# Half norms, group order and W1 products of a hybrid Mamba, attention and feed-forward kernel put in another order

## The chip, the core and the metric

The kernel runs on one core of one Trainium2 chip. The metric is the device time of one execution in microseconds (us); the time given for a kernel is the median of its runs. TensorE has the matrix products, VectorE (DVE) and GpSimd (POOL) the elementwise work, ScalarE (ACT) the activations and most copies out of PSUM, SyncE (SP) the DMAs. Each engine works through its own list in the order written; a semaphore wait at the head of a list holds everything behind it.

## The reference

The input x is 2 batches of 1024 tokens of 128 features, float32. Four blocks follow each other, each as x = x + block(layernorm(x)):

```python
x = x + mamba(layernorm(x))      # projections, convolution, scan over 16 states, gate, W_out
x = x + ffn(layernorm(x))
x = x + attention(layernorm(x))  # softmax over the query axis
x = x + ffn(layernorm(x))

def ffn(x):
    hidden = x @ W1 + b1                                  # 128 -> 512
    imag = w_imag * sin(phases + hidden * 0.1)
    q = hidden + (cos(phases) * w_real + sin(phases) * w_imag) * imag * 0.1
    return relu(q) @ W2 + b2                              # 512 -> 128
```

## The kernel before, in words

**Stages.** Batch 0's scan; a first feed-forward block (`ffn((0, 1))`, batch 0's first feed-forward); batch 1's scan, with batch 0's attention woven into it; a second feed-forward block (`ffn((2, 3, 4, 5))`); batch 1's attention; a last block (`ffn((6, 7))`). The order on every engine is written out by hand.

**Halves and groups.** A half is 512 tokens of a batch. `HALVES` lists the twelve layer norms of a half: norm2 is the one ahead of the first feed-forward, norm3 ahead of the attention, norm4 ahead of the second feed-forward. `GROUPS` are those with a feed-forward behind them (norm2, norm4), numbered 0 to 7. A half's norm goes: `half_norm` on DVE (lines 840, 844, 825: statistics, their aggregate, the variance with its constant), `root` on POOL (455), `normalise` on POOL (467, into xn) or `half_normalise` on DVE (854), `half_turn` on TensorE (1237, four transposes), `half_turned` on ACT (582, the copy into xnT). Before the change half 6 is (norm4, batch 0, second half) and half 7 is (norm2, batch 1, second half). Half 8 and 9 are norm3 of batch 1's two halves, half 10 and 11 their norm4. Batch 1's attention needs halves 8 and 9, and half 9 needs the feed-forward of (norm2, batch 1, second half).

**A unit.** A group has four units, one for each 128 of the 512 hidden features; the second block has units 8 to 23. A unit goes: `up` (TensorE 1351, the W1 product into one of three PSUM banks `UP`), turns (ACT 682), whole turns (ACT 687), minus (DVE 1009), sine (ACT 691), quantum (DVE 1017), relu (DVE 1023), `down` (TensorE 1363, the W2 products into one of two banks `SUM`). Behind a group's last unit `add_out` (DVE 1030) adds it to x. In the loops of `ffn` pass n does turns of unit n, sine and quantum of unit n-1, and `aside(n)` puts foreign work in between. `late` names passes in which the sine of unit n-1 stands ahead of the asides.

**Other names.** `gate` (DVE 979) multiplies the scan's sums by z, `project_y` (TensorE 1341) is W_out, `add_mamba` (DVE 991) its addition to x. `qkv` (1390, 1395) are the attention's projections and `qkv_copies` ACT's copies of them. In the attention a key tile goes: `scores` (1401), `row_max` (DVE 1055), `probabilities` (ACT 714), `turn_probs` (1412), the copies of pT (ACT 721 and DVE 1195), `p_v` (1421), `add_attention` (DVE 1069). `add_b2` (POOL 516) adds the bias b2 to x.

Of the kernel before, what the change touches and what calls it, by code (L numbers as in the profile page):

```python
# [21 lines left out]
TILES = SEQ // P  # L22
# [26 lines left out]
UP, SUM = (2, 1, 4), (0, 3)  # L49
# [7 lines left out]
def convolved(k, h):  # L57
# [47 lines left out]
          ("norm4", 0, 1), ("norm2", 1, 1), ("norm3", 1, 0), ("norm3", 1, 1), ("norm4", 1, 0), ("norm4", 1, 1)]  # L105
# [40 lines left out]
FIRST, DONE = {}, {}  # L146
BANK, BEFORE = [], []
for _s, _b, _n in SIDE_USES:
    FIRST[_s, _b] = len(BANK)
    for _i in range(_n):  # L150

        _bank = SIDE + 2 if (_s, _b) == ("out", 2) else SIDE + (BANK[-1] - SIDE + 1) % 3 if BANK else SIDE
        BEFORE.append(len(BANK) - BANK[::-1].index(_bank) if _bank in BANK else 0)
        BANK.append(_bank)
    DONE[_s, _b] = len(BANK)


def build(nc, hidden, norm_w, w_in, conv_w, w_x, w_dt, b_dt, a_log, d_param, w_out,
          w_q, w_k, w_v, w1, b1, phases, q_real, q_imag, w2, b2, out):
    with ExitStack() as ctx:  # L160
# [277 lines left out]
        def _(pool):  # L438
# [107 lines left out]
            for m in range(2 * NST):  # L546
                products(NCH + m // NST, m % NST // NPT, m % NPT)
                if m == 26:
                    normalise(4)
            normalise(5)  # L550
            for g_, following in ((2, ()), (3, (6,)), (4, (7,)), (5, (8, 9, 10)), (6, (11,)), (7, ())):
                add_b2(g_)
                for i in following:
                    normalise(i)
# [3 lines left out]
        def _(act):  # L558
# [12 lines left out]
            def copy_out(use, dsts, bias=None, func=None, uses=1):  # L571

                for t, dst in enumerate(dsts):
                    w = FIRST[use] + t
# [12 lines left out]
            def half_turned(i):  # L587
                _, b, h = HALVES[i]

                copy_out(("half", i), [xT_of(b)[:, cols(h)]], uses=2 if i == 1 else 1)  # L590
# [84 lines left out]
            def ffn(groups, aside):  # L675

                units = [FC * g_ + f for g_ in groups for f in range(FC)]
                late = (2, 4) if groups[0] < 6 else ()
# [26 lines left out]

            def qkv_copies(b, h):
                copy_out(("qkv", (b, h)), [qT(b)[:, cols(h)], kT(b)[:, cols(h)], flat(vt[:, h * HT:(h + 1) * HT, :])])
# [71 lines left out]
            half_turned(4)  # L779

            def aside(n):
                if n == 4:
                    half_turned(5)
                elif n == 5:
                    mamba_out(2 * NCH - 1)
                elif n == 7:
                    half_turned(6)
                elif n == 11:
# [15 lines left out]
            pT_copy(2 * TILES - 2, 0, 4, None, 2)  # L804
            silu_sin_tables()
            pT_copy(2 * TILES - 1, 1, 4, None, 2)
            half_turned(10)
# [8 lines left out]
        def _(dve):  # L816
# [164 lines left out]
            def add_mamba(q):  # L981
# [3 lines left out]
                if q == 1:  # L985
# [8 lines left out]
            def half_normalise(i):  # L994

                _, b, h = HALVES[i]
                root_known(ROOTS_FIRST + i)
                dve.wait_ge(side_filled, turned_out(i))
                normalise(b, xn, rstd, h * HT, (h + 1) * HT, xn_ready, HT)

            def ffn(groups, aside):
# [34 lines left out]
                late = (2, 4) if groups[0] < 6 else ()  # L1036
                for n in range(n_units + 4):
# [12 lines left out]
                    if n >= 4 and units[n - 4] % FC == FC - 1:  # L1050
                        add_out(units[n - 4] // FC)
# [96 lines left out]
            for m in range(2 * NST):  # L1148
# [6 lines left out]
                if m == 26:  # L1155
                    half_norm(4)
                if m == 29:
# [21 lines left out]
            def aside(n, j):  # L1179
                if (n, j) == (1, 1):  # L1180
                    gate(2 * NCH - 1)
                elif (n, j) == (4, 0):
                    dve.wait_ge(attn_added, TILES)
                elif (n, j) == (5, 3):
                    add_mamba(2 * NCH - 1)
# [3 lines left out]
            half_norm(9)  # L1189
# [16 lines left out]
            dve.wait_ge(attn_added, TILES + HT)  # L1206
            half_norm(10)
            turned(2 * TILES - 2, 0)
            add_attention(2 * TILES - 2, 0, 6)
            turned(2 * TILES - 1, 1)  # L1210
            add_attention(2 * TILES - 1, 1, 7)
# [3 lines left out]
            def aside(n, j):  # L1215
                norm_aside(11, 0, n, j)
            ffn((6, 7), aside)
# [3 lines left out]
        def _(pe):  # L1221
# [131 lines left out]
            def ffn(groups, aside, gated=0):  # L1353
# [3 lines left out]
                def down(U):  # L1357
                    g_, f = U // FC, U % FC
                    pe.wait_ge(act_ready, U + 1)
# [199 lines left out]
```

## Time and profile before

| | us |
|---|---|
| median of 3 runs | 475.15 (474.95 to 475.79) |
| the profiled execution | 473.61 |
| its span, first to last instruction | 471.8 |
| from the scan's last sums to the end of the second block's last W2 products (341.0 to 393.7) | 52.7 |
| from there to batch 1's first exponential (407.10) | 13.4 |
| attention, first exponential to the turn of key tile 6 (434.70) | 27.6 |
| from there to the last addition's end (469.03) | 34.3 |

Over the span TensorE is busy 80%, DVE 80%, ACT 54% and POOL 55%. The share is an average over stages; what a stage waits for is read in that stage.

### The profile page before, as it was taken

How to read it: one execution, taken by the hardware profiler on the slowest of the kernel's cores; microseconds unless marked ns; L12 is line 12 of the kernel's file. 1: busy time of each engine (PE TensorE's matmuls, PEld its weight loads, DVE VectorE, ACT ScalarE, POOL GpSimd, SP SyncE). 2: the span in 40 equal slices, each digit the busy share in tenths (PEclk: the TensorE clock that was granted, in tenths of full speed). 3: DMA queues.
4: the chain of work that ended last, by engine and by line, in shares of the span. 5: the costliest groups of instructions: out<-in, count | busy, mean ns of one | idle time of the engine just before them, and what ended most of it. 6: DMA issues, size and time to landing. Idle time of an engine off the chain costs nothing. (4 is left out here: it accounts for less than half of the span.)

```text
span 471.8 us, 4867 instructions
## 1 busy us (share of the span) xinstructions
PE 378.1 (80%) x1392; PEld 215.9 (46%) x1392; DVE 379.5 (80%) x645; ACT 254.9 (54%) x443; POOL 258.3 (55%) x259
## 2 busy tenths in 40 slices
PE   1959987979595985749989959998968887799785
PEld 1324343423251435425445425653636665577564
DVE  5989989979778989597899997999964983456465
ACT  2266697533557565635655633554565774344563
POOL 4828848856568665266577954778653605000430
PEclk9979989998898799777999998998998998999987
DMA  6235424330023151001122250000000000000001
GB/s 186 63 116 157 136 75 153 134 133 1 0 94 134 44 142 44 0 1 47 44 89 77 76 117 1 1 1 0 1 1 0 24 0 23 1 1 1 0 1 45
DMA packets 18027, 25.54 MB, mean 54 GB/s; under 512 B 2192, under 2 KB 7120, under 8 KB 18000
## 3 DMA queue, kind: packets, MB, share of 16 engines
q1 hardware_dynamic: 18000, 25.23, 17.1%
q8 instruction: 11, 0.18, 0.1%
q14 instruction: 16, 0.13, 0.1%
HBM read 23.92 MB, written 1.31 MB: 53 GB/s over the span
## 5 line engine op out<-in xcount | busy, mean ns | idle before, releaser
L504 POOL TENSOR_TENSOR prod<-hs,c_all 128x512 f32<-128x512 f32 x128 | 164.1, 1304 | 88.1 <-DVE hs L960 64.6
L1302 PE MATMUL ps<-prod,ident 128*128 128x512 f32 x256 | 130.9, 635 | 6.7 <-DVE y L979 6.2
L660 ACT ACTIVATE ps<-delta,a_sb 128x512 f32<-128x512 f32 x128 | 87.8, 691 | 73.5 <-DVE hs L960 70.6
L960 DVE TENSOR_TENSOR_SCAN hs<-ps,state,dbu 128x512 f32<-128x512 f32 x64 | 78.3, 1264 | 4.6 <-issue 3.0
L943 DVE TENSOR_TENSOR dbu<-ps,du 128x512 f32<-128x512 f32 x112 | 72.1, 678 | 10.6 <-PE ps L1296 10.3
L960 DVE TENSOR_TENSOR_SCAN hs<-ps,dbu 128x512 f32<-128x512 f32 x64 | 74.4, 1203 | 3.3 <-issue 2.6
L1302 PEld LDWEIGHTS ps<-prod,ident 128*128 128x128 f32 x256 | 50.7, 201 | 55.5 <-issue 37.9
L455 POOL TENSOR_TENSOR rstd<-var_eps,minus_half 128x4 f32<-128x4 f32 (+1 forms) x15 | 16.6, 1104 | 99.1 <-DVE var_eps L825 94.5
L1296 PE MATMUL ps<-b,bsel 96*128 96x512 bf16 x64 | 26.5, 414 | 37.4 <-DVE dbu L943 34.5
L1363 PE MATMUL ps<-w_sb,u 128*128 128x128 f32 x256 | 39.4, 303 | 15.3 <-DVE u L1023 15.2
L1363 PEld LDWEIGHTS ps<-w_sb,u 128*128 128x128 f32 x256 | 35.6, 211 | 26.5 <-DVE u L1023 21.9
L1351 PE MATMUL ps<-xnT,w_sb 128*128 128x512 f32 x64 | 37.9, 694 | 9.5 <-ACT xnT L582 4.2
L1017 DVE SCALAR_TENSOR_TENSOR u<-delta,coef,ps 128x512 f32<-128x512 f32 x32 | 23.8, 745 | 17.0 <-ACT delta L691 16.5
L1421 PEld LDWEIGHTS ps<-ebuf,delta 128*128 128x128 f32 x256 | 30.9, 192 | 8.6 <-issue 8.6
L1296 PEld LDWEIGHTS ps<-b,bsel 96*128 96x128 bf16 x64 | 6.3, 99 | 61.4 <-DVE dbu L943 54.2
L1009 DVE SCALAR_TENSOR_TENSOR s2buf<-s2buf,sbuf_ 128x512 f32<-128x512 f32 x32 | 24.6, 769 | 11.0 <-ACT s2buf L687 10.9
L1055 DVE TENSOR_REDUCE mx<-ps 128x1 f32<-128x1024 f32 x16 | 19.4, 1214 | 17.4 <-PE ps L1401 17.4
L1421 PE MATMUL ps<-ebuf,delta 128*128 128x128 f32 x256 | 31.3, 275 | 2.0 <-issue 2.0
L1261 PE MATMUL ps<-xnT,wconv 128*128 128x512 f32 x64 | 32.2, 635 | 0.7 <-ACT xnT L582 0.7
L1401 PE MATMUL ps<-du 128*128 128x512 f32 x64 | 31.2, 612 | 0.7 <-ACT du L582 0.7
L714 ACT ACTIVATE zs<-ps,negm 128x1024 f32<-128x1024 f32 x16 | 17.8, 1116 | 24.6 <-DVE negm L1057 24.6
L682 ACT ACTIVATE sbuf_<-ps,b_turns 128x512 f32<-128x512 f32 x32 | 21.7, 679 | 13.0 <-PE ps L1351 12.9
(123 smaller groups left out, 515.7 us busy)
## 6 DMA issues: line engine op xcount, KB each, us to landing
c_all<-bc_scratch SPq DMA_DIRECT2D x32, 512.0 KB, 3.7
b_rows<-bc_scratch SPq DMA_DIRECT2D x4, 1024.0 KB, 8.3
out_dram<-x_tok SPq DMA_DIRECT2D x4, 256.0 KB, 2.3
x_tok<-ttn_a_hidden_states_dram SPq DMA_DIRECT2D x2, 256.0 KB, 3.1
hs<-in_L_attn_a_conv_w_dram SPq DMA_DIRECT2D x1, 512.0 KB, 4.7
x_tok<-ttn_a_hidden_states_dram SPq DMA_DIRECT2D x1, 512.0 KB, 3.9
w_sb<-in_L_ffn_W_dram SPq DMA_DIRECT2D x2, 256.0 KB, 3.8
win_sb<-in_L_attn_a_W_in_dram SPq DMA_DIRECT2D x1, 256.0 KB, 3.7
```

The source lines that it names most:

```text
L504: g.tensor_tensor(prod[:, sl, :], hs[:, sl, :], c_row, ALU.mult).then_inc(prod_ready, 1)
L660: s.activation(ps[:, DA + h, :], delta[:, b, h, c * CH:(c + 1) * CH], ACT.Exp, scale=a_sb[:, h, bass.ds(i * NPT + r, 1)]).then_inc(dA_read ...
L943: v_.tensor_tensor(dbu[:, (2 * r + h) % SLOTS, :], ps[:, BB, :], du[:, b, h, c * CH:(c + 1) * CH], ALU.mult)\
L960: v_.tensor_tensor_scan(hs[:, sl, :], ps[:, DA + h, :], dbu[:, sl, :], initial, ALU.mult, ALU.add)\
L1009: v_.scalar_tensor_tensor(part[:, sl, :], whole[:, sl, :], ROUND, turn[:, sl, :], ALU.subtract, ALU.subtract)\
L1261: ins = mm(ps[:, bank, :], wconv_v[:, tap, h, :], xnT[:, b, tap + c * CH:tap + (c + 1) * CH], start=(tap == 0), stop=(tap == KCONV - 1))
L1296: mm(ps[:, BB, :], flat(bsel[:, bass.ds(i * NPT + r, 1), :]), b3[:, b, c * CH:(c + 1) * CH], start=True, stop=True).then_inc(B_ready, 1)
L1302: mm(ps[:, YY + h, :], ident[:, :], prod[:, (2 * r + h) % SLOTS, :], start=is0(i) and r == 0, stop=True, skip_group_check=True).then_inc(y ...
L1351: mm(ps[:, UP[(U - first) % 3], :], w1_v[:, U % FC, :], xT_of(b)[:, cols(h)], start=True, stop=True).then_inc(hid_in_psum, 1)
L1363: ins = mm(ps[:, SUM[g_ % 2], i * D:(i + 1) * D], act_sb[:, U % SLOTS, i * P:(i + 1) * P], w2_sb[:, f, :], start=(f == 0 and i == 0), stop ...
L1401: ins = mm(ps[:, bank + t, :], kt, qT(b)[:, t * CH:(t + 1) * CH], start=True, stop=True)
L1421: ins = mm(ps[:, bank, 0:D], pT[:, par, i, :], vt[:, i, :], start=(i == 0), stop=(i == TILES - 1))
```

## The change

- Banks: the W1 products of a block use banks 2, 1, 0 and the W2 sums 3, 4 (before 2, 1, 4 and 0, 3). So the first two W1 products of a block need not wait for the gate, which reads banks 3 and 4; the first W2 product does.
- Halves 6 and 7 change places: the second block does (norm4, batch 0), (norm2, batch 1), (norm2, batch 1, second half), (norm4, batch 0, second half).
- Halves 4 and 5 are normed at states 23 and 28 of batch 1's scan (before 26 and 29) and both are turned inside the scan; before, half 5 was turned inside the second block.
- Halves 6, 9 and 11 are normalised on DVE instead of POOL.
- Gate, W_out product and addition of batch 1's second half: gate at the end of pass 1 (before in the middle of it), product in pass 2 (before 4), addition at the end of pass 2 (before 5), read from PSUM without ACT's copy.
- Half 9's norm, and batch 1's first q, k and v, move into the second block's last passes.
- `add_out` follows its unit by 2 passes instead of 4, in the second and last block.
- Attention's end: half 10's statistics and variance behind key tiles 4 and 5; its turn ahead of the turn of key tile 7; the next block's first W1 product ahead of the last `p_v`.

The core of the diff:

```diff
-UP, SUM = (2, 1, 4), (0, 3)
+UP, SUM = (2, 1, 0), (3, 4)
@@ HALVES
-          ("norm4", 0, 1), ("norm2", 1, 1), ("norm3", 1, 0), ("norm3", 1, 1), ("norm4", 1, 0), ("norm4", 1, 1)]
+          ("norm2", 1, 1), ("norm4", 0, 1), ("norm3", 1, 0), ("norm3", 1, 1), ("norm4", 1, 0), ("norm4", 1, 1)]
@@ POOL, in and behind batch 1's scan
-                if m == 26:
+                if m == 23:
                     normalise(4)
-            normalise(5)
-            for g_, following in ((2, ()), (3, (6,)), (4, (7,)), (5, (8, 9, 10)), (6, (11,)), (7, ())):
+                elif m == 25:
+                    add_b2(2)
+                elif m == 28:
+                    normalise(5)
+            add_b2(3)
+            root(ROOTS_FIRST + 6)
+            add_b2(4)
+            normalise(7)
...
@@ ACT, second block
-                elif n == 18:
+                elif n == 13:
                     half_turned(8)
+                elif n in (15, 16, 17):
+                    qkv_copy(1, 0, n - 15)
+                if n == 17:
+                    half_turned(9)
             ffn((2, 3, 4, 5), aside)
             exp_tables()
-            qkv_copies(1, 0)
-            half_turned(9)
@@ DVE, second block
+                elif (n, j) == (2, 3):
+                    add_mamba(2 * NCH - 1)
+                    half_norm(6)
+                elif (n, j) == (3, 3):
+                    half_normalise(6)
+                elif (n, j) == (14, 0):
+                    half_norm(9)
+                elif (n, j) == (15, 1):
+                    half_normalise(9)
-                for i, turn0 in ((6, 4), (7, 7), (8, 15)):
+                for i, turn0 in ((7, 6), (8, 10)):
@@ DVE, attention
-            dve.wait_ge(attn_added, TILES + HT)
-            half_norm(10)
+                    if J == TILES + HT:
+                        dve.wait_ge(attn_added, TILES + HT)
+                        half_norm(10, (0,))
+                    elif J == TILES + HT + 1:
+                        half_norm(10, (1, 2))
@@ TensorE, second block and attention
+                elif (n, j) == (12, 0):
                     half_turn(8)
+                elif (n, j) == (14, 2):
+                    qkv(1, 0)
+                elif (n, j) == (16, 0):
+                    half_turn(9)
...
-                if j == TILES - 1:
-                    pe.wait_ge(attn_added, TILES + j)
+                elif j == TILES - 2:
                     half_turn(10)
+                    turn_probs(TILES + j + 1, 1, 4, True)
+                else:
+                    up(6 * FC, 6 * FC)
```

What this does to the order, at three places. First TensorE at the end of the second block, from the turn of half 8; `w1_sb` is `up`, `w2_sb` is `down` (four products a unit), `wq_sb`, `wk_sb`, `wv_sb` the projections, `ident,xn` a half's turn, `ps<-du` the scores. Before:

```order
L1351 MATMUL ps<-xnT,w1_sb 128x512
L1363 MATMUL ps<-w2_sb,u 128x128 x16
L1237 MATMUL ps<-ident,xn 128x128 x4
L1390 MATMUL ps<-xnT,wq_sb 128x512
L1390 MATMUL ps<-xnT,wk_sb 128x512
L1395 MATMUL ps<-wv_sb,xnT 128x128 x4
L1401 MATMUL ps<-du 128x512 x2
L1237 MATMUL ps<-ident,xn 128x128 x4
```

and after:

```order
L1267 MATMUL ps<-ident,xn 128x128 x4
L1381 MATMUL ps<-xnT,w1_sb 128x512
L1395 MATMUL ps<-w2_sb,u 128x128 x4
L1381 MATMUL ps<-xnT,w1_sb 128x512
L1395 MATMUL ps<-w2_sb,u 128x128 x8
L1415 MATMUL ps<-xnT,wq_sb 128x512
L1415 MATMUL ps<-xnT,wk_sb 128x512
L1420 MATMUL ps<-wv_sb,xnT 128x128 x4
L1395 MATMUL ps<-w2_sb,u 128x128 x4
L1267 MATMUL ps<-ident,xn 128x128 x4
L1395 MATMUL ps<-w2_sb,u 128x128 x4
L1426 MATMUL ps<-du 128x512 x2
```

Half 8's turn and its projections moved ahead of units 22 and 23, with the W2 products of unit 21 just ahead of them, and half 9's turn ahead of those of unit 23.

Second ACT at the same place, after the change: `sbuf_` is turns, `delta` sine, `s2buf` whole turns, `xnT` a half's copy, `du` and `ebuf` the copies of q, k and v; the three lines that begin with the copy to `du` are pass 15.

```order
L593 COPY xnT<-ps 128x512
L693 ACTIVATE sbuf_<-ps,b1_turns 128x512
L702 ACTIVATE delta<-s2buf 128x512
L698 ACTIVATE s2buf<-sbuf_,to_whole 128x512
L693 ACTIVATE sbuf_<-ps,b1_turns 128x512
L702 ACTIVATE delta<-s2buf 128x512
L698 ACTIVATE s2buf<-sbuf_,to_whole 128x512
L593 COPY du<-ps 128x512
L693 ACTIVATE sbuf_<-ps,b1_turns 128x512
L702 ACTIVATE delta<-s2buf 128x512
L698 ACTIVATE s2buf<-sbuf_,to_whole 128x512
```

Before, the copies to `du` and `ebuf` stood behind the whole block; now q's copy stands ahead of unit 23's turns and unit 22's sine.

Third TensorE at the end of batch 1's attention, from the turn of key tile 6 (`ident,zs` is `turn_probs`, `ebuf,delta` is `p_v`). Before:

```order
L1412 MATMUL ps<-ident,zs 128x128 x8
L1421 MATMUL ps<-ebuf,delta 128x128 x8
L1412 MATMUL ps<-ident,zs 128x128 x8
L1237 MATMUL ps<-ident,xn 128x128 x4
L1421 MATMUL ps<-ebuf,delta 128x128 x8
L1351 MATMUL ps<-xnT,w1_sb 128x512 x4
```

and after:

```order
L1437 MATMUL ps<-ident,zs 128x128 x8
L1267 MATMUL ps<-ident,xn 128x128 x4
L1437 MATMUL ps<-ident,zs 128x128 x8
L1446 MATMUL ps<-ebuf,delta 128x128 x8
L1381 MATMUL ps<-xnT,w1_sb 128x512
L1446 MATMUL ps<-ebuf,delta 128x128 x8
L1381 MATMUL ps<-xnT,w1_sb 128x512 x3
```

Half 10's turn moved from behind key tile 7's turn and key tile 6's `p_v` to ahead of both.

## Rows read from the trace of the kernel before

**Rows 1.** Stretches: busy us (count) of PE, PEld, DVE, ACT, POOL; clock; DMA.

```profile
341.00:394.50 53.50, 42.35 (x199) 31.09 (x197) 38.33 (x85) 33.16 (x53) 22.17 (x34) 0.94 0.04 11
407.10:434.70 27.60, 26.29 (x168) 20.58 (x169) 14.58 (x29) 11.32 (x22) 0.00 (x0) 1.00 0.01 1
```

**Rows 2.** Timeline, one undisturbed unit: start, duration, engine, line, names, idle before.

```profile
383.04 0.75 DVE L1017 SCALAR_TENSOR_TENSOR u<-delta,coef,ps 128x512 f32<-128x512 f32 x1 [0.30 <-ACT delta L691]
383.70 0.68 DVE L1009 SCALAR_TENSOR_TENSOR s2buf<-s2buf,sbuf_ 128x512 f32<-128x512 f32 x1
384.30 0.48 DVE L1023 TENSOR_SCALAR u<-u,b_sb 128x512 f32<-128x512 f32 x1
384.42 0.63 ACT L691 ACTIVATE delta<-s2buf 128x512 f32<-128x512 f32 x1 [0.23 <-DVE s2buf L1009]
385.08 0.75 DVE L1017 SCALAR_TENSOR_TENSOR u<-delta,coef,ps 128x512 f32<-128x512 f32 x1 [0.30 <-ACT delta L691]
```

**Rows 3.** Timeline, front of the second block.

```profile
345.39 0.75 DVE L1017 SCALAR_TENSOR_TENSOR u<-delta,coef,ps 128x512 f32<-128x512 f32 x1 [1.83 <-ACT delta L691]
...
354.88 0.72 DVE L1017 SCALAR_TENSOR_TENSOR u<-delta,coef,ps 128x512 f32<-128x512 f32 x1
...
356.10 1.06 PE L1237 MATMUL ps<-ident,xn 128*128 128x128 f32 x4
...
359.85 1.95 PE L1341 MATMUL ps<-wout_sb,y 128*128 128x128 f32 x16
...
363.56 0.75 DVE L1017 SCALAR_TENSOR_TENSOR u<-delta,coef,ps 128x512 f32<-128x512 f32 x1 [2.12 <-ACT delta L691]
```

**Rows 4.** Timeline, from unit 23's quantum to the attention's first exponential.

```profile
390.30 0.75 DVE L1017 SCALAR_TENSOR_TENSOR u<-delta,coef,ps 128x512 f32<-128x512 f32 x1
...
391.62 2.08 PE L1363 MATMUL ps<-w_sb,u 128*128 128x128 f32 x8 [0.82 <-DVE u L1023]
...
395.23 1.12 PE L1390 MATMUL ps<-xnT,wq_sb 128*128 128x512 f32 x2 [0.68 <-ACT xnT L582]
...
402.85 1.98 PE L1401 MATMUL ps<-du 128*128 128x512 f32 x4 [0.68 <-ACT du L582]
...
407.10 1.12 ACT L714 ACTIVATE zs<-ps,negm 128x1024 f32<-128x1024 f32 x1
```

**Rows 5.** Timeline, end of batch 1's attention.

```profile
434.97 0.35 DVE L1069 SCALAR_TENSOR_TENSOR x_tok<-ps,rinv,x_tok 128x128 f32<-128x128 f32 x1 [0.44 <-PE ps L1421]
...
436.62 0.17 DVE L825 TENSOR_SCALAR var_eps<-mv 128x4 f32<-128x4 f32 x1
...
438.54 1.74 POOL L467 TENSOR_SCALAR xn<-x_tok,rstd,shift 128x128 f32<-128x128 f32 x4
...
440.38 0.63 PE L1237 MATMUL ps<-ident,xn 128*128 128x128 f32 x4
...
443.35 0.35 DVE L1069 SCALAR_TENSOR_TENSOR x_tok<-ps,rinv,x_tok 128x128 f32<-128x128 f32 x1 [2.16 <-PE ps L1421]
```

**Rows 6.** Timeline, a half's norm on DVE inside the scan, and what follows it.

```profile
319.98 0.85 DVE L840 BATCH_NORM_STATS2 stats<-x_tok 128x6 f32<-128x128 f32 x4
...
321.46 0.34 DVE L1069 SCALAR_TENSOR_TENSOR x_tok<-ps,rinv,x_tok 128x128 f32<-128x128 f32 x1
```

**Rows 7.** Timeline, first block: POOL and DVE over the same stretch.

```profile
183.39 2.79 POOL L528 TENSOR_TENSOR du<-delta,u 128x1024 f32<-128x1024 f32 x1
183.90 2.57 DVE L1023 TENSOR_SCALAR u<-u,b_sb 128x512 f32<-128x512 f32 x1
...
186.40 1.10 DVE L854 TENSOR_SCALAR xn<-x_tok,mv,rstd 128x128 f32<-128x128 f32 x4
```

**Rows 8.** TensorE: clock of a stretch (0.50 stands last but two), and two starts after idling.

```profile
354.20:357.10 2.90, 2.87 (x12) 2.53 (x12) 2.18 (x10) 0.25 (x1) 0.00 (x0) 0.50 0.00 0
...
354.23 2.08 PE L1363 MATMUL ps<-w_sb,u 128*128 128x128 f32 x8 [2.04 <-DVE u L1023]
...
447.92 1.25 PE L1351 MATMUL ps<-xnT,w_sb 128*128 128x512 f32 x2 [1.99 <-DVE u L1017]
```

More of the change, by code:

```diff
@@ L146 @@
 FIRST, DONE = {}, {}
+FIXED = {("out", 2): SIDE + 2, ("half", 4): SIDE + 2, ("half", 10): DA}
 BANK, BEFORE = [], []
@@ L588, in half_turned @@
                 _, b, h = HALVES[i]
-                copy_out(("half", i), [xT_of(b)[:, cols(h)]], uses=2 if i == 1 else 1)
+                copy_out(("half", i), [xT_of(b)[:, cols(h)]], uses=2 if i in (1, 6) else 1)
             def step(name, k, *args):
@@ L704, in ffn, with qkv_copy @@
                         silu_sin_tables()
+            def qkv_copy(b, h, j):
+                dst = (qT(b)[:, cols(h)], kT(b)[:, cols(h)], flat(vt[:, h * HT:(h + 1) * HT, :]))[j]
+                copy_out(("qkv", (b, h)), [dst], first=j)
             def qkv_copies(b, h):
-                copy_out(("qkv", (b, h)), [qT(b)[:, cols(h)], kT(b)[:, cols(h)], flat(vt[:, h * HT:(h + 1) * HT, :])])
+                for j in range(3):
+                    qkv_copy(b, h, j)
             def probabilities(J, par, bank, reuse):
@@ L1035, in ffn @@
                 n_units = len(units)
-                late = (2, 4) if groups[0] < 6 else ()
-                for n in range(n_units + 4):
+                late = ((4,), (), (1,), ())[groups[0] % 4] if groups[0] < 6 else ()
+                lag = 4 if groups[0] == 0 else 2
+                for n in range(n_units + lag):
                     aside(n, 0)
@@ L1049, in ffn @@
                     aside(n, 3)
-                    if n >= 4 and units[n - 4] % FC == FC - 1:
-                        add_out(units[n - 4] // FC)
+                    if n >= lag and units[n - lag] % FC == FC - 1:
+                        add_out(units[n - lag] // FC)
             def row_max(J, par, bank):
@@ L1205, in _ @@
                     add_attention(J, par, 6 + par)
-            dve.wait_ge(attn_added, TILES + HT)
-            half_norm(10)
[L1208 to L1211, printed above, removed]
+                    if J == TILES + HT:
[3 more added lines that the diff above has]
+                        half_norm(10, (1, 2))
+            for par in range(2):
+                turned(2 * TILES - 2 + par, par)
+            for par in range(2):
+                add_attention(2 * TILES - 2 + par, par, 6 + par)
             dve.wait_ge(attn_added, 2 * TILES)
@@ L1359, in down @@
                     pe.wait_ge(act_ready, U + 1)
+                    if U == units[0] and gated:
+                        pe.wait_ge(y2_ready, gated)
                     if f == 0 and g_ >= 2:
@@ L1472, in _ @@
                     project_y(NCH)
+                elif m == 27:
+                    pe.wait_ge(attn_added, 6)
+                    half_turn(4)
                 J = key_tile_at(m, 1)
@@ L1475, in _ @@
                     if m > PROJECT:
-                        pe.wait_ge(side_copied, DONE["out", NCH])
+                        pe.wait_ge(side_copied, DONE[("half", 4) if m > 27 else ("out", NCH)])
                     p_v(J - 1, 0, SIDE + 2, 1)
```

109 lines of the change are left out of this document (53 added, 56 removed).

## The prediction

> **What bounds the kernel now.** I read the table of stretches first [rows 1]: in the second feed-forward block no engine is busy for more than 42 of 53.5 us and the clock is 0.94, in batch 1's attention TensorE is busy for 26.3 of 27.6 us at full clock. So the attention's middle goes by TensorE's own work, which the change leaves alone, and the block goes by a chain. The timeline shows that chain in a quiet unit [rows 2]: from quantum to minus 0.66 us, to the sine 0.72 (relu stands 0.60 behind minus and ends before the next quantum), to the next quantum 0.66; 2.04 us a unit, and VectorE has 0.3 us to spare in it. The chain of waits is broken in three places. Between unit 11's quantum and unit 12's lie 8.7 us [rows 3], because half 5 is turned only there and W_out's product (1.95 us) is queued with it. From unit 23's quantum to the attention's first exponential lie 16.8 us [rows 4], in which half 8 and 9 are projected with nothing beside them. At the end half 10 and 11 are normed between the last key tiles [rows 5]. The change goes at all three, so I follow the new order hop by hop, in positions on the clock of the profile before.
>
> **First block.** The third W1 product now stands ahead of the scan's last Y sums and delays the gate by about 0.9 us; the relu of unit 1 (0.48) goes from ahead of Mamba's addition to behind it. That leaves about **+0.3** (0 to 0.9).
>
> **End of the scan.** VectorE does the same work at other states, 1.48 us a half's norm [rows 6]. ScalarE's copy of half 4 now waits, ahead of state 28's decay, for a turn that TensorE does in state 27; with TensorE at full clock I estimate that the scan ends **0.15** later (0 to 2.0, the upper end being the same work at half clock).
>
> **Second block, front.** Unit 8 starts early, but the gate still needs the last sums, now with another W1 product ahead of them: gate at 346.5 (before 346.1, where quantum 8 ends [rows 3]), done 347.7. Quantum 9, minus 10 and relu 9 end at 349.4. VectorE then waits for W_out: unit 8's W2 products, one W1 product (about 1 us each, they wait for the gate and for quantum 9), then 1.95 us of W_out [rows 3]: 351.6. Addition 0.7, half 6's norm 1.45: quantum 10 at 353.75. Behind relu 10 half 6 is normalised on VectorE, 1.02 net [rows 7]: quantum 11 at 356.55, 1.7 later than before. Minus 12 then meets POOL's addition of b2. How such a meeting goes is seen in the first block [rows 7]: a relu, 0.48 us otherwise, took 2.57 and ended 0.29 behind POOL's instruction. I take 0.6. Quantum 12 at 359.2; before 363.56: **-4.3**.
>
> The Trainium skill (GPSIMD Engine Reference, Key points) says that POOL shares its SBUF interfaces with VectorE and contends with VectorE's instructions of two SBUF inputs or in a two-port mode. By that rule the three normalisations that leave POOL would also free VectorE of meetings, by an estimate at most three times 0.5 us, 1.5 us off the sum; no row here shows such a meeting priced, and the sum takes nothing for it.
>
> **Units 12 to 19** carry what they carried, in another order: quantum 19 at 376.5, 4.4 us ahead of before (unit 20's would be 378.6 against 383.04 [rows 2]).
>
> **Half 8's turn.** Its norm stands behind quantum 17 (372.1); the variance is there 1.7 us later. From a variance to the turn lie 3.8 us undisturbed (436.62 to 440.38 [rows 5]); beside VectorE's work I take 4.3. The turn, 0.65, is at 378.1 ahead of W1 and W2 products, and ScalarE holds its copy of it ahead of unit 21's turns and unit 20's sine: quantum 20 at 380.6 instead of 378.6, **+2.0** (1.4 to 2.7).
>
> **Half 9's norm** (1.45) and the sum's addition (0.65) then stand ahead of quantum 21, which before had them elsewhere: 384.4; before 385.08 [rows 2]. **+1.7.**
>
> **The new wait.** In pass 15 ScalarE's first instruction is the copy of q. q stands on TensorE behind unit 21's W2 products, these wait for relu 21, which ends 386.15. Behind the copy are unit 23's turns and unit 22's sine, and VectorE waits for that sine. TensorE has then idled since 383.4, 2.8 us. After 2.04 us of idling it came back at clock 0.50, 1.2 GHz, and eight W2 records took 2.08 us; after 1.99 us two W1 records took 1.25, full speed [rows 8]. So I take half clock: W2 1.9, q 1.85 (1.12 at full clock [rows 4]), copy 0.55, turns 0.55, sine 0.65: quantum 22 at 391.65. That is 7.25 us for a unit instead of 2.04 (5.45 at full clock). Half 9's normalisation on VectorE, in front of minus 23, adds 1.0: quantum 23 at 394.7; before 390.30: **+4.4**.
>
> **Hand-off.** Behind it relu 22's and 23's W2 products with half 9's turn between them, after another 2.65 us of idling, so again at half clock: TensorE is free at 398.45 (396.85 at full clock). First halves of the scores 1.75, q of half 9 1.0, its copy 0.6: second halves at 401.85; from there to the first exponential it was 4.25 us [rows 4]: 406.1, before 407.10. So the projections of half 8 that are hidden now (5.4 us of the 16.8) pay for the 4.4 us and leave **-1.0**, the scan's 0.15 in it.
>
> **Attention's end.** Key tile 5's addition ends at 435.3; aggregate and variance of half 10 now follow it alone, so its turn can come at 439.4 instead of 440.38 [rows 5]. But TensorE now has key tile 7's turn and both last `p_v` queued behind that turn, and it is idle from 435.74: 3.7 us. At half clock: turn 0.9, key tile 7's turn 1.75, `p_v` 2.3, a W1 product 0.85, `p_v` 1.95: the last addition at 447.0 instead of 443.35 [rows 5], +3.65 (+2.1 at full clock). Of that the last block gives back some 1.15, an estimate (0 to 2): half 11 is normalised on VectorE without POOL's hops, against one meeting with b2's addition. **+2.5.**
>
> **Sum:** 0.3 - 1.0 + 2.5 = +1.8. The profiled execution took 473.61 (471.8 of span and 1.8 around it), so 475.4; the median of the runs is 1.54 higher: **476.95**. A measurement can tell about 0.2%, 0.95 us, from no change.
>
> **Rivals.**
> - *TensorE keeps its clock.* If it stays at 2.4 GHz through the three idle stretches, unit 22 wins 1.8, the hand-off 1.6, the tail 1.6, so -3.2: 471.9, faster. For it: a start at full speed after 1.99 us. Against: half speed after 2.04, and these are 2.65 to 3.7 us. It decides from the point where two of the three hold. Chance 0.22.
> - *The copy of q doesn't wait*, because relu 21 comes earlier than I read or half 9's norm is hidden: unit 22 keeps its 2.04 us, -5.2: 471.75. Against it stands the order of both engines. 0.12.
> - *One of the three idle stretches stays at full clock*, -1.6 to -1.8: 475.2, no difference. 0.23.
> - *ScalarE is held in the scan*: if TensorE does state 27 at half clock, its copy of half 4 comes 2 us later and the scan with it: 478.9. TensorE has under 1 us of idling ahead of it there. 0.07.
>
> **How the numbers follow.** The forecast (slower by 1.8 us) has 0.36; its own range, from the bounds above, is 475.9 to 479.0. Slower: 0.36 and 0.07, 0.43. Same: 0.23. Faster: 0.22 and 0.12, 0.34. The range for 8 in 10 reaches down to 471.5, where both faster rivals still lie, and up to 479.5 for the held scan.
>
> **What the profile will show.** Right: unit 12's quantum some 4 us earlier against the scan's end; a copy to `du` on ScalarE with some 5 us of idling ahead of it, then a quantum 7 us behind the one before; W2 records of 2 us around it; TensorE idle 3.7 us ahead of half 10's turn; last addition of the attention some 12 us behind the turn of key tile 6 (8.65 before). Wrong: if those two waits are shorter than 2 us, or if no W2 group near them takes 2 us. Were the 8.7 us of the front to stay, the whole would be slower by 4 us more.

## The result, and the profile after

The changed kernel takes 479.72 us, median of 4 runs (478.21 to 481.95); the kernel before, beside it, 475.05 (471.43 to 475.79). The ratio is 1.0096, with a 95% interval of 1.0057 to 1.0135: slower by 4.7 us, where 1.8 were forecast. The execution profiled took 481.95, the longest of the four, so its length as a whole isn't set against that of the profile before; its parts are. To have a second profile of each, both kernels were run again later, unaltered:

> The changed kernel once more, unaltered, so that its parts can be read in a second execution and its time stands beside the others on one chip. By the first comparison 479.7 to 480.4. If the clock decides the tail, this execution's part from key tile 6's turn to the last addition lies anywhere from 10.8 us (full clock after the wait for half 10) to 13.7 (half clock), while the copy of q waits its 6 to 7 us again.

It took 480.05 us (ratio 1.0097, 1.0058 to 1.0136).

> The kernel before once more, unaltered, for a second execution of it with a profile. If the slow start of the attention belongs to the change (a wait 0.3 us longer ahead of key tile 0's turn), the first exponential to the last addition takes 36.2 to 36.5 us here again and the last block 25.7. If the first profile of the kernel before was a lucky one, its attention starts at half clock here too, 38 us, and the 2 us are no part of the loss. Time 475.0 to 475.9.

It took 475.52 us (ratio 1.0016, 0.9990 to 1.0043). The four profiles, cut at the same instructions, read from the timelines:

| part, us | before, 1st and 2nd | after, 1st and 2nd | forecast |
|---|---|---|---|
| start to the end of batch 0's scan | 171.5, 175.2 | 174.0, 172.5 | |
| first block | 33.4, 33.7 | 34.0, 34.0 | +0.3 |
| batch 1's scan | 136.3, 136.4 | 137.1, 137.1 | +0.15 |
| from there to the attention's first exponential | 65.9, 66.0 | 64.8, 64.8 | -1.15 |
| from there to key tile 6's turn | 27.6, 27.6 | 29.6, 29.4 | 0 |
| from there to the last addition of the attention | 8.65, 8.65 | 10.8, 10.9 | +3.65 |
| from there to the end of the last block's last addition | 25.7, 25.7 | 27.1, 27.1 | -1.15 |

The first row is work that the change doesn't touch, and there the executions differ by up to 3.7 us; behind it two executions of one kernel agree within 0.3 us in every part. So the parts are compared from there: from the end of batch 0's scan on it is 297.5 and 298.0 before, 303.4 and 303.3 after.

**The new wait.** The timeline of the changed kernel in the second block, from unit 21's W2 products to the first exponential, which answers to [rows 4]:

```profile
391.64 2.08 PE L1395 MATMUL ps<-w_sb,u 128*128 128x128 f32 x8 [2.69 <-DVE u L1041]
393.50 1.55 PE L1415 MATMUL ps<-xnT,wq_sb 128*128 128x512 f32 x2
...
395.10 0.58 ACT L593 COPY du<-ps 128x512 f32<-128x512 f32 x1 [6.48 <-PE ps L1415]
...
396.16 0.63 ACT L702 ACTIVATE delta<-s2buf 128x512 f32<-128x512 f32 x1
...
396.82 0.75 DVE L1035 SCALAR_TENSOR_TENSOR u<-delta,coef,ps 128x512 f32<-128x512 f32 x1 [5.24 <-ACT delta L702]
...
399.65 1.16 PE L1395 MATMUL ps<-w_sb,u 128*128 128x128 f32 x8 [2.84 <-DVE u L1041]
...
409.89 1.12 ACT L730 ACTIVATE zs<-ps,negm 128x1024 f32<-128x1024 f32 x1
```

ScalarE idles 6.48 us ahead of the copy of q (to `du`); it is released by q, which follows the W2 products of relu 21 at 2.08 us, half clock. Unit 22's quantum, at 396.82, stands 7.0 us behind unit 21's (forecast 7.25). The W2 products behind the next wait, of 2.84 us, took 1.16, full clock, where half was forecast. The first exponential comes 1.1 us earlier against the scan's end than before.

The front, which answers to [rows 3]: W_out's product and quantum 12 in the changed kernel's timeline.

```profile
347.00 0.75 DVE L1035 SCALAR_TENSOR_TENSOR u<-delta,coef,ps 128x512 f32<-128x512 f32 x1 [0.70 <-ACT delta L702]
...
353.63 1.95 PE L1371 MATMUL ps<-wout_sb,y 128*128 128x128 f32 x16
...
363.25 0.75 DVE L1035 SCALAR_TENSOR_TENSOR u<-delta,coef,ps 128x512 f32<-128x512 f32 x1 [0.30 <-ACT delta L702]
```

Its scan ended 3.9 us later on its clock than in the profile before, so quantum 12, at nearly the same position, is 4.2 us earlier against the scan's end.

**The attention's start.** Of the kernel before (second profile) and of the changed one, the stretch ahead of TensorE's wait, key tile 0's turn with the wait ahead of it (from the timeline), and the stretch from that turn on. Columns of the stretches as in [rows 1]; the clock stands last but two.

```profile
407.60:410.70 3.10, 3.10 (x14) 1.77 (x12) 2.47 (x3) 0.59 (x1) 0.00 (x0) 1.00 0.00 0
...
412.59 1.06 PE L1412 MATMUL ps<-ident,zs 128*128 128x128 f32 x8 [1.83 <-issue]
...
412.60:415.60 3.00, 3.00 (x16) 2.04 (x17) 0.95 (x3) 1.47 (x3) 0.00 (x0) 1.00 0.03 5
```

```profile
406.50:409.60 3.10, 2.87 (x13) 1.62 (x11) 2.67 (x4) 0.78 (x2) 0.00 (x0) 1.00 0.00 0
...
411.51 1.83 PE L1437 MATMUL ps<-ident,zs 128*128 128x128 f32 x8 [2.14 <-ACT zs L730]
...
411.50:414.50 3.00, 2.99 (x10) 2.30 (x11) 0.76 (x2) 1.28 (x3) 0.00 (x0) 0.52 0.02 5
```

The same products stand just ahead of the wait in both; TensorE idles for 1.83 us before and for 2.14 after (1.99 in the second profile). Before, it comes back at clock 1.00; after, at 0.52, and does 10 records in 3 us instead of 16. To key tile 6's turn that makes 1.8 to 2.0 us which the prediction doesn't have: it took the attention's middle to be left alone.

**The attention's end.** The changed kernel's timeline from key tile 6's turn to the last addition, which answers to [rows 5]:

```profile
439.47 1.04 PE L1437 MATMUL ps<-ident,zs 128*128 128x128 f32 x8
...
440.42 0.17 DVE L842 TENSOR_SCALAR var_eps<-mv 128x4 f32<-128x4 f32 x1
...
442.33 1.73 POOL L468 TENSOR_SCALAR xn<-x_tok,rstd,shift 128x128 f32<-128x128 f32 x4
444.12 0.66 PE L1267 MATMUL ps<-ident,xn 128*128 128x128 f32 x4 [3.61 <-POOL xn L468]
...
444.62 1.04 PE L1437 MATMUL ps<-ident,zs 128*128 128x128 f32 x8
...
450.31 0.35 DVE L1088 SCALAR_TENSOR_TENSOR x_tok<-ps,rinv,x_tok 128x128 f32<-128x128 f32 x1 [2.41 <-PE ps L1446]
```

The wait is there (3.61 us; forecast 3.7), with key tile 7's turn and both last `p_v` behind it. Here TensorE came back at full clock, and the last addition stands 10.84 us behind key tile 6's turn.

**The last block.** The changed kernel's timeline around half 11:

```profile
453.99 1.11 DVE L871 TENSOR_SCALAR xn<-x_tok,mv,rstd 128x128 f32<-128x128 f32 x4
...
455.18 1.65 POOL L517 TENSOR_TENSOR x_tok<-x_tok,b_sb 128x512 f32<-128x512 f32 x1 [1.37 <-DVE xn L871]
455.62 1.49 DVE L1041 TENSOR_SCALAR u<-u,b_sb 128x512 f32<-128x512 f32 x1
...
457.16 2.08 PE L1395 MATMUL ps<-w_sb,u 128*128 128x128 f32 x8 [1.79 <-DVE u L1041]
...
459.03 1.06 PE L1267 MATMUL ps<-ident,xn 128*128 128x128 f32 x4
...
460.13 0.59 ACT L593 COPY xnT<-ps 128x512 f32<-128x512 f32 x1 [3.15 <-PE ps L1267]
...
461.86 0.75 DVE L1035 SCALAR_TENSOR_TENSOR u<-delta,coef,ps 128x512 f32<-128x512 f32 x1 [3.09 <-ACT delta L702]
```

Half 11 is normalised by 455.1, but its turn stands on TensorE behind unit 24's W2 products. These wait for relu 24, which comes late (the normalisation, 1.11, is ahead of minus 25) and takes 1.49 instead of the 0.48 of an undisturbed one [rows 2], because it meets POOL's addition of b2, as the relu of [rows 7] met POOL's product. Then both run at half clock, ScalarE waits 3.15 us for the turn, and VectorE 3.09 for the sine behind it. The block takes 1.4 us longer than before; 1.15 less were forecast.

**The scan.** Mamba's addition of batch 1's first half, on VectorE, and POOL's products of the same time, first in the kernel before, then in the changed one:

```profile
310.17 2.94 POOL L504 TENSOR_TENSOR prod<-hs,c_all 128x512 f32<-128x512 f32 x2 [1.35 <-PE ps L1302]
311.13 0.85 DVE L991 TENSOR_TENSOR x_tok<-y,x_tok 128x512 f32<-128x512 f32 x1
```

```profile
315.36 2.94 POOL L505 TENSOR_TENSOR prod<-hs,c_all 128x512 f32<-128x512 f32 x2
315.65 1.53 DVE L1008 TENSOR_TENSOR x_tok<-y,x_tok 128x512 f32<-128x512 f32 x1
```

In both the addition begins within the first of POOL's two products (1.27 us) and ends 0.55 us behind that product. In the changed kernel that product starts right behind half 4's normalisation, now at state 23, and so stands 0.7 us later against the addition, which takes 1.53 instead of 0.85 us (1.53 to 1.56 in every profile with the changed order). That is 0.7 of the 0.75 by which the scan is longer.

### The profile page after: what moved, and what is told of

It reads as the page before. It is cut to its first block and busy times, and to the rows that moved or that the text cites. A ratio compares the mean times of both kernels' runs of the same rounds, so it can differ in the third digit from the quotient of the medians.

```text
span 480.2 us, 4860 instructions
## 1 busy us (share of the span) xinstructions
PE 379.7 (79%) x1392; PEld 216.9 (45%) x1392; DVE 385.5 (80%) x657; ACT 253.4 (53%) x442; POOL 251.9 (52%) x241
## 5 line engine op out<-in xcount | busy, mean ns | idle before, releaser
L1332 PE MATMUL ps<-prod,ident 128*128 128x512 f32 x256 | 129.5, 628 | 6.7 <-DVE y L996 6.2
L1381 PE MATMUL ps<-xnT,w_sb 128*128 128x512 f32 x64 | 39.0, 708 | 9.5 <-DVE u L1035 7.6
L730 ACT ACTIVATE zs<-ps,negm 128x1024 f32<-128x1024 f32 x16 | 17.8, 1116 | 27.6 <-DVE negm L1076 27.6
L702 ACT ACTIVATE delta<-s2buf 128x512 f32<-128x512 f32 x32 | 20.1, 629 | 22.6 <-DVE s2buf L1027 22.6
```

Of the source, the lines that this page charges most:

```text
L1332: mm(ps[:, YY + h, :], ident[:, :], prod[:, (2 * r + h) % SLOTS, :], start=is0(i) and r == 0, stop=True, skip_group_check=True).then_inc(y ...
L1381: mm(ps[:, UP[(U - first) % 3], :], w1_v[:, U % FC, :], xT_of(b)[:, cols(h)], start=True, stop=True).then_inc(hid_in_psum, 1)
```

## The experiments

The theory: the steps of the second block went as forecast in their sum, and the loss is made in three places, the attention's start (half clock), its end (the queue behind half 10's turn) and the last block (the queue ahead of half 11's turn). The rivals: the copy of q is the whole loss; or the slow places belong to single executions. Each kernel is the changed one with the edit shown; ratios are to the kernel before, run beside it. What separates two edited kernels is given between their medians; by their ratios it comes out up to 1.2 us more or less, and where the intervals of the ratios overlap its size isn't shown.

**The whole tail put back.** The order of [rows 5] on TensorE, ScalarE and VectorE (half 10's turn in the bank of one of the side uses), and half 11 on POOL; of its edit the two lines that stand for the last block, and VectorE's at the attention's end:

```diff
-            root(ROOTS_FIRST + 11)
+            normalise(11)
...
-                if (n, j) == (1, 1):
-                    half_normalise(11)
...
-                    if J == TILES + HT:
-                        dve.wait_ge(attn_added, TILES + HT)
-                        half_norm(10, (0,))
-                    elif J == TILES + HT + 1:
-                        half_norm(10, (1, 2))
+            dve.wait_ge(attn_added, TILES + HT)
+            half_norm(10)
```

> The changed kernel with the attention's end and the last block as before: half 10's statistics behind key tile 6's row of work, its turn behind key tile 7's, the first W1 product of the last block behind the last p_v, half 11 normalised on POOL. If the loss sits where the two profiles put it (attention's end +2.2, last block +1.4), it runs 3.6 us below the changed kernel: 476.1. If those 3.6 us belong only to the one slow execution that was profiled and the loss is made in the second block, it stays at 479 to 480. By the prediction's own term (+2.5) 477.2.

474.36 us, ratio 0.9964 (0.9941 to 0.9988): 5.7 below the changed kernel (480.05), clear of noise, and a little faster than the kernel before. The last addition stands 8.65 us behind key tile 6's turn again, the last block takes 24.1. So the copy of q isn't the whole loss, for it still waits here (6.53 us); the tail is more than the loss.

**q ahead of the W2 products.**

```diff
-                elif (n, j) == (14, 2):
+                elif (n, j) == (14, 1):
                     qkv(1, 0)
```

> One word of order: q, k and v of half 8 stand on TensorE ahead of unit 21's W2 products instead of behind them. If unit 22's 7 us come from the copy of q that waits for relu 21 by way of these products, the step from quantum 21 to quantum 22 falls to 2.0 to 2.8 us, unit 23's quantum comes 4.5 us earlier, and the first exponential with it, since the hand-off behind unit 23 keeps its length: 475.0 to 475.7. If TensorE's queue is the limit of that stretch (the W2 products that are now pushed back by q, k and v, 2 us), half of it comes back at the hand-off: about 477.5. If something else held ScalarE, 479.7.

478.29 us, ratio 1.0039 (1.0008 to 1.0070). The timeline of VectorE's quanta 21 and 22, then of TensorE from the attention's start and at half 10's turn:

```profile
388.64 0.75 DVE L1035 SCALAR_TENSOR_TENSOR u<-delta,coef,ps 128x512 f32<-128x512 f32 x1
390.68 0.75 DVE L1035 SCALAR_TENSOR_TENSOR u<-delta,coef,ps 128x512 f32<-128x512 f32 x1 [0.30 <-ACT delta L702]
...
406.12 3.40 PE L1426 MATMUL ps<-du 128*128 128x512 f32 x4
...
437.85 1.11 PE L1267 MATMUL ps<-ident,xn 128*128 128x128 f32 x4 [3.62 <-POOL xn L468]
...
438.76 1.91 PE L1437 MATMUL ps<-ident,zs 128*128 128x128 f32 x8
440.47 3.58 PE L1446 MATMUL ps<-ebuf,delta 128*128 128x128 f32 x16
```

The unit is back at 2.04 us, and the first exponential stands 60.1 us behind the scan's end instead of 64.8: the wait is what it was read to be, worth 4.7 us there. The median is 1.8 lower, with overlapping intervals. In the profile the attention's start is at half clock as before the edit, and behind half 10's wait TensorE came back at half clock here: from key tile 6's turn to the last addition 13.65 us instead of 10.84, so that 2.8 of the 4.7 are lost again.

**The wait for the first exponential filled** with two unused products:

```diff
             qkv(1, 1, q=False)
-            pe.wait_ge(side_copied, DONE["qkv", (1, 1)])
             pe.wait_ge(out_read, 6)
+            for _ in range(2):
+                mm(ps[:, 4, :], w1_v[:, 0, :], xT_of(1)[:, cols(0)], start=True, stop=True)
+            pe.wait_ge(side_copied, DONE["qkv", (1, 1)])
```

> Two further W1-sized products, whose result nobody reads, stand on TensorE in the 2.1 us in which it waits for the first exponential of batch 1's attention. If the attention's start is 2 us longer because TensorE comes back from that wait at half clock, key tile 0's turn takes 1.06 instead of 1.83 and key tile 2's scores 1.9 instead of 2.8, and the whole is 2.0 us shorter: 477.7. If that start was slow only in the one execution profiled, no change, 479.7. If the products only get in the way, up to 0.5 longer, 480.2.

478.15 us, ratio 1.0046 (1.0013 to 1.0080). The stretch behind the wait:

```profile
411.20:414.20 3.00, 3.00 (x17) 2.04 (x17) 0.94 (x3) 1.47 (x3) 0.00 (x0) 1.00 0.00 0
```

Clock 1.00, and the first exponential to key tile 6's turn takes 27.60 as in the kernel before, 1.98 less. The median is 1.9 lower, with overlapping intervals. The counter-test is the same filling in the kernel before:

> The kernel before with two unused W1-sized products on TensorE in its wait for the first exponential of the attention. In the changed kernels these were worth 1.9 and 2.15 us. If the half clock after that wait is the change's, nothing is to be had here: 475.0 to 476.0. If the kernel before loses it in most of its executions, 473.3 to 474.2.

475.81 us, ratio 1.0006 (0.9982 to 1.0030), and 27.60 in its profile: there is nothing to be had where the clock isn't lost. So by the profiles the slow start belongs to the change; what it costs the median isn't shown.

**Half 11 on POOL again**, alone (the first two pieces of the whole tail's edit):

> The changed kernel with half 11 alone normalised on POOL again, as in the kernel before, behind b2's addition for the group ahead. If the last block is longer by 1.4 because VectorE's normalisation delays its queue and relu meets POOL's addition, 478.3. If POOL's hops cost what the prediction gave them (1.15 more than VectorE's way), 480.9. If the last block's excess is TensorE's clock alone, which this leaves as it is, 479.7.

478.47 us, ratio 1.0049 (1.0026 to 1.0071), 1.6 below the changed kernel. Its timeline of VectorE's relu 24 and what follows:

```profile
454.98 0.48 DVE L1041 TENSOR_SCALAR u<-u,b_sb 128x512 f32<-128x512 f32 x1
...
455.61 1.07 PE L1393 MATMUL ps<-w_sb,u 128*128 128x128 f32 x8
...
457.81 0.66 PE L1265 MATMUL ps<-ident,xn 128*128 128x128 f32 x4 [1.13 <-POOL xn L468]
...
458.50 0.59 ACT L593 COPY xnT<-ps 128x512 f32<-128x512 f32 x1 [2.16 <-PE ps L1265]
```

The relu takes 0.48, the W2 products follow at once at full clock, and although half 11 is normalised 2.3 us later against quantum 24 (453.33 and 453.72), its turn comes 1.6 us earlier. The last block takes 23.4 us instead of 27.1. That is 3.7 in the profile's last block and 1.6 in the medians (the intervals overlap); here, too, TensorE came back from half 10's wait at half clock (13.6 us to the last addition), which takes 2.75 of it back.

**Half 10's turn put back**, with its early statistics and half 11 on VectorE kept (TensorE's part of the edit; ScalarE's copy of half 10 goes behind key tile 7's as well):

```diff
-                if j < TILES - 1:
-                    turn_probs(TILES + j, j % 2, 4, True)
+                turn_probs(TILES + j, j % 2, 4, True)
                 if j + 2 < TILES:
                     scores1(j + 2)
-                elif j == TILES - 2:
-                    half_turn(10)
-                    turn_probs(TILES + j + 1, 1, 4, True)
-                else:
-                    up(6 * FC, 6 * FC)
+                if j == TILES - 1:
+                    half_turn(10)
                 p_v(TILES + j, j % 2, 6 + j % 2, 2)
+            up(6 * FC, 6 * FC)
```

> The changed kernel with one thing of its tail put back: half 10's turn stands on TensorE behind key tile 7's turn (and its copy on ScalarE behind that tile's), the first W1 product behind the last p_v; half 10's early statistics and half 11's normalisation on VectorE stay. If the queue behind half 10's turn is what lengthens the attention's end, the last addition comes 8.7 to 9.3 us behind key tile 6's turn instead of 10.8 to 13.7, and the whole takes 476 to 477. If the statistics, which now stand among the key tiles on VectorE, are the cost, the end stays long and the time at 478.5 to 480.

475.67 us, ratio 1.0017 (0.9990 to 1.0044): 4.4 of the loss of 4.7 are gone with this order alone, clear of noise (3.8 by the ratios). The timeline:

```profile
436.12 1.04 PE L1437 MATMUL ps<-ident,zs 128*128 128x128 f32 x8
...
437.98 2.02 PE L1446 MATMUL ps<-ebuf,delta 128*128 128x128 f32 x16 [0.83 <-ACT delta L737]
...
439.84 1.04 PE L1437 MATMUL ps<-ident,zs 128*128 128x128 f32 x8
440.77 0.66 PE L1267 MATMUL ps<-ident,xn 128*128 128x128 f32 x4
...
443.84 0.35 DVE L1088 SCALAR_TENSOR_TENSOR x_tok<-ps,rinv,x_tok 128x128 f32<-128x128 f32 x1 [1.91 <-PE ps L1446]
```

TensorE waits 0.83 us instead of 3.61, and the last addition stands 7.72 us behind key tile 6's turn. That is 0.93 less than before the change: in the profile the early statistics are a gain, it is the turn's place in the queue that loses.

**Half 10's wait filled**, with six unused products and then with three ahead of `half_turn(10)`:

> The changed kernel with six unused W1-sized products on TensorE in the 3.6 us in which it waits for half 10's normalisation, so that it comes back at full clock each time. Putting the turn back gave 4.4. If half of that is the clock, as the prediction split it (3.65 at half, 2.1 at full clock), the time lies between: 478 to 479, the last addition always 10.8 us behind key tile 6's turn. If the queue is all of it, no change, 480.

480.44 us (1.0093, 1.0056 to 1.0129). The six took 5.44 us (a product is two records of 0.43), more than the 3.6 that they were to fill, and delayed the last addition by some 1.4; this run says nothing on the clock.

> The changed kernel with three unused W1-sized products (0.86 us each at full clock) in the 3.6 us of waiting for half 10's normalisation; six took 5.4 us and delayed the turn by 1.4. With three the turn comes on time and always at full clock: the last addition 10.8 us behind key tile 6's turn, and the time 1.0 to 1.8 below the changed kernel, 478.2 to 479.0, if about half of its executions come back from that wait at half clock. If the clock is not lost there as a rule, 480.

478.14 us (1.0066, 1.0039 to 1.0093), with this timeline:

```profile
440.05 2.86 PE L1561 MATMUL ps<-xnT,w_sb 128*128 128x512 f32 x6
...
443.84 0.66 PE L1267 MATMUL ps<-ident,xn 128*128 128x128 f32 x4 [0.93 <-POOL xn L468]
...
450.03 0.35 DVE L1088 SCALAR_TENSOR_TENSOR x_tok<-ps,rinv,x_tok 128x128 f32<-128x128 f32 x1 [2.41 <-PE ps L1446]
```

The last addition stands 10.85 us behind key tile 6's turn at full clock, and the median falls by 1.9. The changed kernel's own profiles are at full clock there too, and the intervals overlap: that the clock behind this wait makes a part of the 4.4, and the queue the rest, is argued and not shown. This profile shows something else, on the last block. Half 11's turn is queued as in the changed kernel and unit 26's quantum comes as late, 11.54 us behind the last addition, but the clock behind it differs; first a stretch of the changed kernel, then of this one:

```profile
456.00:466.20 10.20, 8.27 (x25) 5.88 (x26) 6.25 (x10) 5.09 (x9) 0.82 (x1) 0.50 0.01 2
```

```profile
460.30:470.50 10.20, 8.62 (x45) 6.63 (x46) 7.91 (x14) 8.88 (x16) 0.00 (x0) 1.00 0.09 28
```

The last block takes 25.4 us here instead of 27.1: 1.7 of its length is half clock behind the turn.

**Half 11's turn ahead of unit 24's W2 products**, half 11 on VectorE, on the kernel with half 10's turn put back:

```diff
-                if (n, j) == (2, 0):
+                if (n, j) == (1, 1):
                     half_turn(11)
```

> The kernel with half 10's turn put back, and half 11's turn ahead of unit 24's W2 products on TensorE instead of behind them; half 11 stays on VectorE. If the last block is long because this turn waits for relu 24 by way of those products (and then runs at half clock), the copy of half 11 comes some 3 us earlier, the last block takes 23.5 to 24.5 us instead of 27.1 to 27.4, and the whole about 472.7. If VectorE's normalisation itself, ahead of minus 25, is the cost (1.1 us, and 1.0 for the relu that meets POOL's addition), the block shortens by 1 at most: 474.7 or above.

475.64 us, ratio 0.9997 (0.9973 to 1.0022). The timeline:

```profile
453.15 0.60 PE L1267 MATMUL ps<-ident,xn 128*128 128x128 f32 x4
453.55 1.49 DVE L1041 TENSOR_SCALAR u<-u,b_sb 128x512 f32<-128x512 f32 x1
...
454.82 0.57 ACT L593 COPY xnT<-ps 128x512 f32<-128x512 f32 x1
...
457.00 0.75 DVE L1035 SCALAR_TENSOR_TENSOR u<-delta,coef,ps 128x512 f32<-128x512 f32 x1 [0.30 <-ACT delta L702]
```

The meeting is as long as it was (1.49), but the copy no longer waits and the last block takes 24.3 us instead of 27.35. Of these 3 us 2.8 lie between quantum 25 and quantum 26 (2.04 us instead of 4.82): the wait for the W2 products, and the half clock at which they and the turn then ran (2.08 and 1.06 us; here 1.16 and 0.60), by an estimate from these records 1.4 each. VectorE's normalisation and its meeting, still here, don't make the block long. The medians don't show it: this kernel and the one that it is built on differ by 0.03 us (by the ratios 0.2%, within both intervals). The two profiles differ elsewhere too. The attention's start is at half clock in the one and at full clock in the other (29.6 and 27.9 us to key tile 6's turn), and this execution had the longest way of all to the end of batch 0's scan, 175.6 us, the other one of the shortest, 171.25. So neither need stand for its median; why 3 us of a profile don't reach it stays open.

**The repairs together.** Tail as before and q ahead; then with the attention's wait filled; then with half 10's early statistics kept; and with half 11 on VectorE, its turn ahead:

> Both repairs together: the tail as before, and q, k and v of half 8 ahead of unit 21's W2 products. If the two losses are separate, 474.4 less the 2.2 that the second repair showed by itself: 472.2; with the whole 4.7 us by which the first exponential came earlier there, 469.7. If what is saved ahead of the attention comes back in it through TensorE's clock, 474.

> As the kernel with both repairs, and two unused W1-sized products on TensorE while it waits for the first exponential. If the slow start of the attention is the clock after that wait, it is 1.5 to 2.5 us below that kernel, 468 to 470.5, with key tile 0's turn at 1.06 and key tile 2's scores at 1.9. If the clock is lost somewhere else in exchange, the same time as that kernel.

> What the runs so far speak for, together: half 10's turn behind key tile 7's, its early statistics kept, half 11 normalised on POOL, q, k and v of half 8 ahead of unit 21's W2 products, two unused products ahead of the attention's first turn. Beside the kernel with the whole tail as before, it differs by half 10's early statistics. If these are worth the 0.9 us by which the last addition came earlier where they stood alone (7.7 behind key tile 6's turn instead of 8.65), 466.7. If they only move the end of VectorE's queue, 467.6.

> The best of the earlier parts in the other form: half 10's turn put back with its early statistics, q, k and v ahead of unit 21's W2 products, two unused products ahead of the attention, and half 11 normalised on VectorE with its turn ahead of unit 24's W2 products. Its last block took 24.3 us where it stood with half 11 on VectorE; with half 11 on POOL it took 25.1 in this surrounding. By that 467.0 to 467.7. If the turn ahead of the W2 products is worth no more than it showed in the medians, 468.4 to 469.

| kernel | us | ratio to before |
|---|---|---|
| tail as before, q ahead | 469.76 | 0.9893 (0.9862 to 0.9925) |
| the same, wait filled | 467.61 | 0.9856 (0.9821 to 0.9891) |
| early statistics kept, half 11 on POOL | 468.44 | 0.9858 (0.9814 to 0.9901) |
| early statistics kept, half 11 on VectorE, turn ahead | 468.74 | 0.9870 (0.9820 to 0.9921) |

With the tail out of the way, q ahead gives 4.6 us (3.4 by the ratios; between the two profiles 3.7), clear of noise, and the filling 2.15, with overlapping intervals. The last three can't be told apart; they are faster than the kernel before by 1.3% or more. So the 0.9 us of the early statistics and the form of the last block, which their profiles show (7.72 against 8.65 us; 23.4 to 25.1 us), aren't shown by the medians.

## Why the prediction was right in sign and short in size

- **Front, half 8's turn, half 9's norm, the wait for q: right.** Against the scan's end quantum 12 came 4.2 us earlier (forecast 4.5), quantum 23 5.7 later (4.25), the first exponential 1.1 earlier (1.15): units 13 to 21 lost 1.4 more than forecast, and the hand-off, at full clock, gave it back: that the sum fits so well is luck. Putting q ahead priced the wait at 4.7 where 5.2 had been read; in the two profiles in which TensorE kept full clock there (half 11 on POOL, six fillers), unit 22 took 5.6 us where 5.45 had been forecast for it. The rival "the copy of q doesn't wait" is dead.
- **The queue behind half 10's turn: right.** The forecast was 2.1 at full clock and 3.65 at half; measured were 2.2 at full clock, and 3.8 to 5.0 in the three profiles that came back at half (attention's wait filled 12.49, half 11 on POOL 13.59, q ahead 13.65, against 8.65). The sum had taken half clock; the changed kernel's own two profiles had full, 1.45 less. In the medians it costs 4.4 against its early statistics in the old order; taking off the 0.93 that these gain in the profile, 3.5 against the kernel before.
- **The last block: the step that failed.** "Of that the last block gives back some 1.15" had the wrong sign: 1.4 longer. The prediction counted POOL's hops that go and the meeting that comes, and not where the turn of half 11 stands: behind W2 products that wait for a relu, which the normalisation itself delays. This is 2.55 us of the miss in the profiles; 1.7 of it is half clock behind that turn, by the run with three fillers, and with full clock there the block, 25.4 us, gives back 0.3 of the 1.15. The medians don't resolve it.
- **The attention's start: a step that was missing.** "TensorE's own work, which the change leaves alone" is right of the work and wrong of the clock: a term of 1.9 us that it put at nothing, shown in the profiles by filling the wait in both kernels.
- **Scan and first block: mis-sized**, +0.75 and 0.3 to 0.6 instead of 0.15 and 0.3. In the scan it is Mamba's addition that meets POOL's product, 0.7 us, a meeting that the prediction hadn't counted. The rival "held in the scan" isn't what happened: ScalarE waits 2.35 us for half 4's turn in the first profile, but VectorE idles only 0.3 us behind it. Neither was tried by a run.
- **"TensorE keeps its clock" is neither right nor wrong.** In the first profile it kept it in two of the three stretches, the hand-off (2.84 us of waiting) and half 10's wait (3.61), and lost it at unit 21 (2.69); [rows 8] had made half clock likely for all three. By the rival that meant a faster kernel; it was slower by the last block and the attention's start, which no case held.

Put together, the profiles have 5.5 us from the end of batch 0's scan on; the prediction's sum was 1.8. The medians differ by 4.5 to 4.7.

The relu that meets POOL's addition took 1.49 instead of 0.48 us. The Trainium skill (GPSIMD Engine Reference, Key points) says that POOL and VectorE share SBUF interfaces, and that some of VectorE's instructions contend for them; the trace shows it of this relu. The run with the turn ahead keeps that meeting and its last block is short all the same, so it isn't what made the block long. The prediction's "at most three times 0.5 us" for such meetings has no row behind it: this one cost 1.0, the one in the scan 0.7.

## What to carry to other kernels

When a result is made ready earlier, ask what its consumer stands behind, and what stands behind its consumer: both turns here were ready sooner, one blocked work that was ready and the other waited behind work that wasn't. Price a reordering on TensorE at both clocks, also in stretches whose instructions it doesn't touch. And put a wait's repair on top of the others before judging it: of the 4.7 us that q ahead gained ahead of the attention, 2.8 were lost again in its own profile at half 10's turn, and with the tail repaired 3.7 reached the end.

## What was not expected of the hardware

- The clock after a wait isn't given by the wait's length. Ahead of key tile 0's turn TensorE idled 1.83 us in both profiles of the kernel before and came back at full clock; with the changed order and no filling there it idled 1.99 to 2.14 us and came back at half clock in eight of ten profiles. The other two (half 11's turn ahead, and half 10's wait filled with three) had 2.14 us as well, and full clock. In the 18 us ahead of that wait TensorE had been busy for 14.0 us before and 14.2 after (first profiles). Behind half 10's wait of 3.61 to 3.62 us, with the changed order, it came back at full clock twice and at half clock three times. The Trainium skill (TensorE: Matmul & The Clock Gate, "What's actually happening") says that the point of the change varies between runs of one kernel; the two profiles of the kernel before agree: in the 15 us that begin 10 us behind the end of batch 0's scan the granted clock was 0.77 in one and 0.66 in the other. Why the order makes half clock the rule at the attention's start is open; whether the 0.16 to 0.31 us more of idling have a part in it wasn't tried.
- Two executions of one kernel differ most ahead of the end of batch 0's scan: by 3.7 us there and 0.5 behind it in the kernel before, by 1.6 and 0.1 in the changed one. Over all profiles that end came between 171.2 and 175.6 us; why wasn't looked into.
